# Rescheduled first stage and block edges of an eight-core transformer layer, with the scaling of the quantised weights on GpSimd

### What is the reference?

```python
x = x + attn(layernorm(x))          # q, k, v projections, rope, softmax(q k / 8) v, Wo
h = layernorm(x); x0 = x
for blk in range(3):
    y = gelu(layernorm(qlora(h, 2 * blk)))
    h = qlora(y, 2 * blk + 1) + h
x = x0 + h
# qlora: x @ w.T + bias + (x @ la.T) @ lb.T,  w = (q / 7.5 - 1) * repeat(scale, 16)
```

### What does the change do?

In stage one ScalarE normalises (scale and shift in one activation) in place of GpSimd; statistics, inverse deviation, normalisation and transposes go in steps of two tiles; eight input tiles are held where six were; the projections use four PSUM banks where they used two; and the squares for the bound are taken of the unrotated K and Q, five of the six groups on GpSimd, among the projections. The rotation of the last K group moves to the start of stage two. In stage two the projections start at the first step of each block, all in five steps; the selection of denominators moves from the third step to the sixth, the reciprocals from steps 3 to 6 to steps 6 to 9; and the eviction of `ps_o` and that of `ps_d` have semaphores of their own. The shift and scaling of the codes goes from one VectorE instruction to two GpSimd instructions; `w_sum` waits for them.

```diff
 EPS = 1e-5
 SAFETY = 1.1025 / 64.0
-NX = 6
+NX = 8
 NPB = 6
 
 
 
-SINGLE = [["L", "L", "L", "L"], ["NK0", "L", "L", "L"], ["NK1", "L", "L", "NQ"], ["BT", "L", "BB", "L"]]
+
+SINGLE = [["L", "L", "L", "L"], ["NK0", "L", "L", "NK1"], ["L", "L", "NQ", "BT"], ["BB", "L", "L", "L"]]
 
 
 def plan_pair(p):
...
     uses = []
     for q in range(4):
         s0 = 32 * q
-        if p > 0 or q > 0:
-            uses.append((s0 + 2, 1, "SEL", 0))
         for b in range(5):
             if big:
                 kind, arg = big.pop(0)
-                uses.append((s0 + 4 + 6 * b, 5 if b < 4 else 4, kind, arg))
-            if b < 4:
-                kind = "L" if p == 7 else SINGLE[q][b]
-                uses.append((s0 + 9 + 6 * b, 1, kind, 0))
-                if p == 7 and q == 0 and b < 3:
-                    uses.append((s0 + 12 + 6 * b, 1, "L", 0))
+                uses.append((s0 + 6 * b, 5, kind, arg))
+            if b == 0:
+                if p > 0 or q > 0:
+                    uses.append((s0 + 5, 1, "SEL", 0))
+            else:
+                kind = "L" if p == 7 else SINGLE[q][b - 1]
+                uses.append((s0 + 5 + 6 * b, 3 if b == 4 and (p, q) != (7, 3) else 1, kind, 0))
+                if p == 7 and q == 0 and b < 4:
+                    uses.append((s0 + 8 + 6 * b, 1, "L", 0))
     return uses
 
 
 def make_plan():
     first = [(("K", tb), ("V", 2 * tb), ("V", 2 * tb + 1)) + ((("Q", tb),) if tb < 4 else ())
              for tb in range(8)]
-    n = sum(len(f) for f in first) + 5
+    n = sum(len(f) for f in first) + 8
     plan, unit = [], 0
     for p in range(NPAIR):
...
+                def ybank(u):
+
+                    tile = ps_x if u % 4 < 2 else ps_y
+                    return tile[:, (u % 2) * 512:(u % 2) * 512 + 512]
+
                 XT3 = XT[:, :].rearrange("p (c t) -> p c t", c=NCH)
+
+                RG = {("K", 0): 0, ("Q", 0): 1, ("K", 1): 2, ("Q", 1): 3, ("K", 2): 4,
+                      ("K", 3): 5}
+
+                NR = {0: (0, 0), 1: (0, 2), 2: (64, 0), 3: (64, 2), 4: (0, 1), 5: (64, 1)}
...
-                    for g in range(32):
-                        g_.wait_ge(x_rs, g // 4 + 1)
-                        if g >= 4:
-                            g_.wait_ge(x_tp, g - 3)
-                        g_.tensor_scalar(
-                            out=xn[:, (g % 4) * 1024:(g % 4) * 1024 + 1024],
-                            in0=xt[:, (g % NX) * 1024:(g % NX) * 1024 + 1024],
-                            scalar1=mv[:, 2 * g:2 * g + 1], scalar2=rs[:, g:g + 1],
-                            op0=ALU.subtract, op1=ALU.mult).then_inc(x_nrm, 1)
-                        if g == 8:
-                            g_.dma_start(wqk[:, 2048:4096], wqk_in[1]).then_inc(wqk_ld[1], 16)
-                            g_.dma_start(wvb[:, 2048:4096], wv_in[1]).then_inc(wv_ld[1], 16)
+                    for r in range(5):
+
+                        g_.wait_ge(raw_done, r + 1)
+                        if r >= 2:
+                            g_.wait_ge(nm_done, r - 1)
+                        c0 = (r % 2) * 1024
+                        g_.tensor_tensor(sqb[:, c0:c0 + 1024], raw[:, c0:c0 + 1024],
+                                         raw[:, c0:c0 + 1024], ALU.mult).then_inc(sqg_done, 1)
+                    g_.dma_start(wqk[:, 2048:4096], wqk_in[1]).then_inc(wqk_ld[1], 16)
+                    g_.dma_start(wvb[:, 2048:4096], wv_in[1]).then_inc(wv_ld[1], 16)
...
+                def norm1(t, r, u):
+
+                    row = NR[r][0]
+                    for j in range(2):
+                        ins = t.matmul(ybank(u)[row + 32 * j:row + 32 * j + 32, :], blk,
+                                       sqb[:, (r % 2) * 1024 + j * 512:
+                                           (r % 2) * 1024 + j * 512 + 512],
+                                       start=True, stop=True, tile_position=(0, row + 32 * j))
+                    ins.then_inc(aux_full, 1)
...
+                AFTER = {k: [] for k in range(18)}
+                for tb in range(8):
+                    first, second = 2 * tb + 3, 2 * tb + 4
+                    if tb == 7:
+                        first = second = 17
+                    AFTER[first] += [("K", tb)]
+                    AFTER[first] += [("V", 2 * tb)]
+                    AFTER[second] += [("V", 2 * tb + 1)] + ([("Q", tb)] if tb < 4 else [])
+                for k, r in ((8, 0), (9, 1), (12, 2), (13, 3), (16, 4)):
+                    AFTER[k] += [("N", r)]
+                AFTER[17] = [("K", 7), ("V", 14), ("V", 15), ("N", 5)]
...
+                            if u >= 4:
+                                t.wait_ge(aux_free, u - 3)
+                            if kind == "N":
+                                if arg == 5:
+                                    t.wait_ge(sqq_done, 1)
+                                else:
+                                    t.wait_ge(sqg_done, arg + 1)
+                                norm1(t, arg, u)
+                            else:
+                                if kind == "K":
+                                    t.wait_ge(x_t, 4 * (arg + 1))
                                 for m in range(16 if kind == "V" else 8):
-                                    proj_mm(t, 0, kind, arg, m, u)
-                                u += 1
-
-                    for i in range(3):
-                        t.wait_ge(sqq_done, 2 * (i + 1))
-                        t.wait_ge(aux_free, u - 1)
-                        norm_mm(t, u)
-                        u += 1
+                                    proj_mm(t, 0, kind, arg, m, u, ybank(u))
...
+                    for k in range(18):
+                        if k < 16:
+                            s.wait_ge(x_mv, k + 1)
+                            s.activation(lnv[:, 2 * k:2 * k + 2], mv[:, 4 * k:4 * k + 4].rearrange(
+                                "p (t k) -> p t k", k=2)[:, :, 1], AF.Ln, bias=cols[:, 96:97])
+                            s.drain()
+                            s.activation(rs[:, 2 * k:2 * k + 2], lnv[:, 2 * k:2 * k + 2],
+                                         AF.Exp, scale=-0.5).then_inc(x_rs, 1)
+                        if 1 <= k < 17:
+                            s.wait_ge(x_nb, k)
+                            for g in (2 * k - 2, 2 * k - 1):
+                                if g >= 4:
+                                    s.wait_ge(x_tp, g - 3)
+                                s.activation(xn[:, (g % 4) * 1024:(g % 4) * 1024 + 1024],
+                                             xt[:, (g % NX) * 1024:(g % NX) * 1024 + 1024],
+                                             AF.Identity, scale=rs[:, g:g + 1],
+                                             bias=nb[:, g:g + 1]).then_inc(x_nrm, 1)
+                        if k >= 2:
+                            for g in (2 * k - 4, 2 * k - 3):
+                                s.wait_ge(x_tp, g + 1)
+                                s.activation(XT3[:, :, g * 128:(g + 1) * 128],
+                                             tbank(g).rearrange("p (c t) -> p c t", c=NCH),
+                                             AF.Identity).then_inc(x_t, 1)
...
+                    def shift(k):
+
+                        v.wait_ge(x_rs, k + 1)
+                        v.scalar_tensor_tensor(
+                            out=nb[:, 2 * k:2 * k + 2],
+                            in0=mv[:, 4 * k:4 * k + 4].rearrange(
+                                "p (t k) -> p t k", k=2)[:, :, 0],
+                            scalar=-1.0, in1=rs[:, 2 * k:2 * k + 2], op0=ALU.mult,
+                            op1=ALU.mult).then_inc(x_nb, 1)
...
+                    shift(15)
+                    for u, (ko, kind, arg) in enumerate(order):
+                        if ko + 2 >= 16 and not (kind == "N" and arg == 5):
+                            if kind == "V" and arg == 14:
+                                v.tensor_tensor(sqb[:, 1024:2048], raw[:, 1024:2048],
+                                                raw[:, 1024:2048], ALU.mult
+                                                ).then_inc(sqq_done, 1)
+                            if kind == "K" and arg == 6:
+                                v.wait_ge(rope_done, 4)
+                            evict(kind, arg, u)
+                            if kind == "V" and arg == 13:
+                                rope("K", 2, 4)
...
+                            if kt == 1 and j > 1:
+                                t.wait_ge(d_ev, j // 32)
...
-                                cuts = (0, 3, 3, 6, 6, 8) if ns == 5 else (0, 4, 4, 8, 8)
+                                cuts = (0, 3, 3, 6, 6, 8)
...
-                        v.tensor_copy(oraw[:], ps_o[:])
-                        v.tensor_copy(denb[:], ps_d[:])
-                        v.drain().then_inc(o_ev, 1)
+                        v.tensor_copy(oraw[:], ps_o[:]).then_inc(o_ev, 1)
+                        v.tensor_copy(denb[:], ps_d[:]).then_inc(d_ev, 1)
...
```

(142 more changed lines are left out.)

102 lines of the change are left out of this document (29 added, 73 removed).

### Where does the old version spend its time?

How to read it: one execution, slowest core, us unless ns; L and a number is a source line. 1 busy time by engine, 2 the same in 40 slices (tenths; PEclk the granted TensorE clock), 3 DMA queues, 4 the chain that set the end, 5 groups by cost and what they waited for, 6 DMA issues and landing times. The chain is left out here.

```text
span 2017.9 us, 32615 instructions; the slowest of 8 cores (2002.2 to 2017.9 us)
## 1 busy us (share of the span) xinstructions
PE 1694.8 (84%) x10714; PEld 628.7 (31%) x10850; DVE 887.7 (44%) x1384; ACT 1419.0 (70%) x1466; POOL 267.0 (13%) x193
## 2 busy tenths in 40 slices
PE   1555899899899989989999988787367899999899
PEld 1333223223223323323323322222133434434333
DVE  3453453553454455454345355433147232232533
ACT  1222899899889979889988889999324674674560
POOL 5883000000000000000000000000034000000700
PEclk9777999999999989999999999999689999999999
DMA  6531321321321321221222122142476010110413
GB/s 191 148 105 34 80 63 31 71 56 38 90 51 43 74 53 38 61 61 45 56 60 53 32 64 61 40 108 64 115 238 203 32 43 1 43 42 13 175 42 125
DMA packets 70333, 148.40 MB, mean 74 GB/s; under 512 B 8864, under 2 KB 29728, under 8 KB 69152
## 3 DMA queue, kind: packets, MB, share of 16 engines
q1 hardware_dynamic: 52640, 111.96, 17.3%
q0 software_dynamic: 17536, 34.36, 9.2%
HBM read 121.91 MB, written 33.55 MB: 77 GB/s over the span
## 5 line engine op out<-in xcount | busy, mean ns | idle before, releaser
L713 ACT ACTIVATE pp<-ps_s,biasM 128x1024 bf16<-128x1024 f32 x1024 | 1099.7, 1114 | 130.0 <-PE ps_s L607 103.1
L604 PE MATMUL ps_s<-qb,kb 64*128 64x512 bf16 x1024 | 398.0, 389 | 75.0 <-ACT pp L713 63.4
L607 PE MATMUL ps_s<-qb,kb 64*128 64x512 bf16 x1024 | 400.4, 391 | 0.0
L620 PE MATMUL ps_o<-pp,vb 128*64 128x512 bf16 x1024 | 323.5, 398 | 16.4 <-DVEq L737 14.4
L622 PE MATMUL ps_o<-pp,vb 128*64 128x512 bf16 x1024 | 323.9, 398 | 0.0
L227 PE MATMUL ps_x<-XT,wqk 128*128 128x512 bf16 x710 | 206.9, 400 | 26.7 <-DVE raw L246 16.6
L628 PE MATMUL ps_d<-pp,mats 128*32 128x512 bf16 x2048 | 208.0, 396 | 0.0
L604 PEld LDWEIGHTS ps_s<-qb,kb 64*128 64x128 bf16 x1024 | 94.8, 93 | 358.6 <-issue 358.5
L900 POOL DMA_DIRECT2D qc<-qwT_in x96 | 50.7, 529 | 1156.7 <-DVE tS L760 1089.4
L1153 PE MATMUL ps_m<-hT,wl 128*128 128x512 bf16 x751 | 182.5, 384 | 2.1 <-DVE ysq L1306 1.2
L1182 PE MATMUL ps_m<-wl,yb 128*128 128x512 bf16 x746 | 178.8, 380 | 1.3 <-issue 0.3
(11 more groups left out here) (110 smaller groups left out, 1706.3 us busy)
## 6 DMA issues: line engine op xcount, KB each, us to landing
sc<-sT_in SPq DMA_DIRECT2D x96, 256.0 KB
xt<-x_in SPq DMA_DIRECT2D x32, 512.0 KB, 4.0
swb<-raw SPq DMA_DIRECT2D x192, 64.0 KB, 2.0
qc<-qwT_in POOLq DMA_DIRECT2D x96, 128.0 KB, 4.0
w_bf<-wout SPq DMA_DIRECT2D x48, 256.0 KB, 3.7
wl<-w_bf POOLq DMA_DIRECT2D x6, 2048.0 KB, 8.7
yb<-x_in SPq DMA_DIRECT2D x16, 512.0 KB, 5.6
x2scr<-yb SPq DMA_DIRECT2D x16, 512.0 KB, 3.4
```

What stands on the lines that cost most here:

```text
L604: t.matmul(ps_s[:, o0:o0 + 512], kb[0:64, k0:k0 + 128], qb_[0:64, q0:q0 + 512], start=True, stop=True, tile_position=(0, 0))
L607: t.matmul(ps_s[:, o0 + 512:o0 + 1024], kb[64:128, k0:k0 + 128], qb_[64:128, q0:q0 + 512], start=True, stop=True, tile_position=(64, 0)).t ...
L620: t.matmul(ps_o[0:64, :], vb[:, v0:v0 + 64], pp[:, b0:b0 + 512], start=(kt == 0), stop=(kt == 31), tile_position=(0, 0))
L713: s.activation(pp[:, (j % NPB) * 1024:(j % NPB) * 1024 + 1024], ps_s[:, (j % 2) * 1024:(j % 2) * 1024 + 1024], AF.Exp, bias=biasM[:, p % 2 ...
```

### How long did it take before?

| stretch, us | PE | DVE | ACT | POOL | clock |
|---|---|---|---|---|---|
| 0 to 50 | 6.33 | 17.13 | 6.05 | 26.68 | 1.00 |
| 50 to 100 | 26.24 | 24.39 | 12.79 | 42.78 | 0.80 |
| 100 to 150 | 26.68 | 29.59 | 10.92 | 42.09 | 0.77 |
| 150 to 200 | 29.26 | 16.44 | 12.88 | 17.25 | 0.74 |
| 345 to 550 | 189.58 | 95.29 | 182.43 | 10.02 | 0.99 |
| 800 to 1000 | 185.92 | 90.38 | 178.28 | 8.45 | 0.98 |
| 1250 to 1380 | 104.92 | 52.47 | 126.27 | 8.45 | 1.00 |

### What was expected?

The prediction took the first stage, before the first exponential, and the edges between attention blocks as the path to the end. It summed 2018 - 62 (first stage) - 50 (edges) + 5 (GpSimd scaling) = 1911 us, range 1880 to 1946.

### Did it help?

Faster: a run takes 4.0% less time than it did.

The changed kernel takes 1937.64 us, the median of 4 runs (1936.96 to 1939.04); its time is 0.9602 of the kernel before, 95% interval 0.9583 to 0.9621, so 4.0% or some 81 us less. The measured time lies 27 us above the predicted 1911 us, inside the range of 1880 to 1946. All times here are medians of fast runs; in some executions the cores of one die show a lower granted clock and the time is longer, and those are left out.

What follows compares the result with a forecast made beforehand.

Steps and rivals of the forecast that it cites:

- First stage: Before the first exponential: VectorE becomes the limit once ScalarE normalises, so the exponentials start at about 132 us, 62 us earlier.
- Block edges: Between attention blocks: projection matmuls at the edge and accumulators released one by one save 1.6 us at each of 31 edges, 50 us.
- Scaling on GpSimd: In attention: moving it off VectorE counts 0; GpSimd's two operations, 1.9 us each, add 5 us in the last pair's first block.
- The last stage: After the attention stage: claimed to be unchanged, with no term in the sum.
- The strongest way to the other side: VectorE in w_sum waits for GpSimd, delaying TensorE 1.5 us at each of 96 units, 144 us: 2055 us; chance of slower 0.04.

### Why was the prediction right in direction and 27 us too low?

**The main cause of the outcome** is two gains that add and one cost. With the new first stage (ScalarE normalises in place of GpSimd, two tiles a step, four banks for the projections) the first exponential starts at 159.1 us, where it was 193.4: 34 us. With the new plan of attention (projections from the first step of each block, later selection) and the accumulators released one by one, attention falls from 1231.2 to 1170.5 us: 61 us, measured with the scaling on VectorE. GpSimd's scaling then gives back 16 of them: attention takes 1186.2 us. With the first stage of before put back the kernel took 0.9777 of the old time, the whole change 0.9602; attention stayed the same with either first stage (1185.0 and 1186.2 us).

**First stage: the step that failed.** The prediction took VectorE's busy time as the limit, put the first exponential at 132 us and the gain at 62 us. It was 34. The move from GpSimd (3.85 us a tile) to ScalarE (1.23 us) was seen rightly, though 1.05 us was assumed. But VectorE's order of work put each step's statistics behind evictions that waited for TensorE, whose transposes waited for ScalarE, which waited for those statistics. One core shows 44.7 us of ScalarE waiting for statistics and 42.0 us of transposes waiting for ScalarE. With only the evictions and rotations moved one step later in VectorE's order the first exponential came at 130.7 us, and the kernel took 1909.3 us. So the 132 us were within reach of these engines; the order did not reach them. Part of that gain may be TensorE's granted clock, which rose with it (median of the cores 0.83 to 0.93 between 50 and 100 us). Waits for the half-swapping transfers were a smaller part: issued sooner, they brought the start to 152.7 us. Busy time alone did not give the time of a stage in which three engines wait for one another in turn.

**Block edges: the mechanism was there, but it was not all of the gain.** The prediction expected 1.6 us at each of 31 edges, 50 us, from TensorE no longer standing there. Attention gained 61 us with the scaling left on VectorE, but the starts of the exponentials put only some 34 us of it behind the edges, 1.1 us for each; some 24 us lie at the ends of the blocks, where TensorE had waited for VectorE to empty a bank for the projections, 21 us on one core. The prediction did not name these waits. At an edge of before, the value matmul waited 2.08 us and matmuls behind it then took 0.6 us where 0.38 to 0.40 is usual:

```profile
556.81 0.63 PE L620 MATMUL ps_o<-pp,vb 128*64 128x512 bf16 x1
```

The granted clock there, from 556.7 to 559.8 us, was 0.51, the lower of its two levels, 1.2 GHz; just before, TensorE had stood those 2.08 us. After the change, TensorE projects while VectorE evicts, and the granted clock is 1.00 in the windows between 200 and 1000 us, where it was 0.97 to 0.99 in those of before between 345 and 1000. The separate semaphores, put alone into the kernel before, gave 10.3 us of attention and 0.58% of the time; the rest needs the new plan. Which of the plan's moves gives most was not tried one by one.

**Scaling on GpSimd: nothing for many units, but too small a cost for the others.** The prediction counted 0 for most units and 5 us for the last pair's first block. Put back on VectorE, the scaling left attention 15.7 us shorter. In the last pair it costs 6 to 7 us: with only that pair's units on VectorE, the pair took 138.8 us in place of 145.7, because GpSimd needs about 6 us from one scaled unit to the next and the plan gives 3.4. The estimate of 1.9 us an operation was high (1.52 and 1.24 us); but the round trip also holds the issue of a load and some 2.5 us in which GpSimd executes nothing, 5.8 us in all. The other 9 us arise in the first, fifth and seventh pair; the second, third, fourth and sixth, 44 of the 96 units, take the same time within 0.1 us with the scaling on either engine. In one core VectorE stood 5.4 and 4.3 us for GpSimd in the first two units. In another, TensorE waited 6.9 us in the first seven pairs for VectorE's evictions and squares, and 0.2 us with the scaling on VectorE. Why those pairs and not the others was not isolated.

VectorE's own work on SBUF slows beside GpSimd. Groups of core 0, 245 to 1250 us, before and then after:

```profile
L275 DVE TENSOR_TENSOR kb<-raw,ropC 128x1024 bf16<-128x1024 bf16 x26 | 17.8, 684 | 0.0
...
L246 DVE TENSOR_SCALAR raw<-ps_x,cols 128x512 bf16<-128x512 f32 x79 | 59.2, 749 | 138.9 <-PE ps_x L227 136.1 <-issue 2.8
```

```profile
L282 DVE TENSOR_TENSOR kb<-raw,ropC 128x1024 bf16<-128x1024 bf16 x24 | 27.5, 1145 | 0.0
...
L253 DVE TENSOR_SCALAR raw<-ps_x,cols 128x512 bf16<-128x512 f32 x73 | 54.7, 750 | 131.3 <-PE ps_x L234 131.2
```

The same multiply of two SBUF operands takes 1145 ns where it took 684; the eviction from PSUM is unchanged. With the scaling back on VectorE and all else as changed, the multiply takes 683 ns again. In the changed kernel it is the overlap that counts: the 6 of these 24 multiplies that ran beside no GpSimd arithmetic took 684 ns, the 13 beside GpSimd's multiply 1505 on average. The Trainium skill, page "SBUF — State Buffer", section "Who interferes with whom", has it that a VectorE instruction with two SBUF inputs contends with a GpSimd instruction that reads SBUF, and one with at most one such input outside the two-port modes does not; this trace agrees, 684 to 1145 ns against 749 to 750. Yet the slower multiplies by themselves need not cost time: in the sixth pair of core 0 two of the four took 1.65 us, and the pair was no longer than with the scaling on VectorE.

**Luck in the sum.** In attention the gain was 11 us larger than predicted and the cost 11 us larger; the two errors cancel by chance, and the net 45 us came out as predicted. So the miss of 27 us is nearly all that of the first stage, 28 us by these medians.

**The last stage: not expected.** It was counted as unchanged, and its instructions are; yet the median of the cores falls by 9.3 us, from 589.0 to 579.7, and from the slowest core before to the slowest after by 3.9. On core 0 the first output projection waited 7.7 us for its attention rows before and not after, and the weights kept TensorE about 31 us in both. Why those rows came sooner was not followed up; the tails of the other runs lie between 581 and 587 us.

**The strongest way to the other side** that the prediction named, VectorE held by GpSimd at each of 96 units for 144 us, happened at seven units on the slowest core; all that the scaling on GpSimd cost attention was 15.7 us, a ninth of that.

### What carries over to other kernels?

Where several engines pass one tile round, sum the waits of the ring as well as busy times: if A waits for B, B for C and C for A, a step more of slack in one engine's order of work can be worth as much as moving work: here 28 us, against the 34 us of the new first stage. At the edge of an accumulation, give TensorE independent work in the steps in which the accumulator is evicted, and look for its other waits too: here two fifths of the gain in attention lay away from the edges. An operation moved off an engine that isn't the limit gained nothing here, and it cost 16 us: the new engine's round trip must fit the closest spacing in the plan, not the mean one.

### What did the runs show of the hardware?

On GpSimd a one-input `tensor_scalar` over 128 x 512 in bf16 took 1.48 us (median), longer than the two-input `tensor_tensor` over the same size, 1.16 us. VectorE's multiply for the rotary embedding slowed from 684 to 1145 ns on average with this work beside it. In the first stage TensorE's granted clock between 50 and 100 us was 0.93 (median of eight cores) with VectorE's evictions one step later and 0.83 without, with the same matmuls in the stage, more of which fell into that stretch. Behind one block edge of the kernel before, where TensorE had stood 2.08 us, the granted clock was 0.51 for some 3 us.
